# Attention weights and values as one f32 matmul in place of three bf16 matmuls, in a transformer layer on eight cores

**Profiler page.** The page is one execution under the profiler, slowest core; times in us unless marked ns, Lnnn a source line. Parts: engine busy times, 40 slices in busy tenths (PEclk is TensorE's granted clock), DMA queues, the critical chain, the costliest instruction groups (busy, mean ns, idle before and its releaser), DMA issues.

```text
span 9061.7 us, 90556 instructions; the slowest of 8 cores (9020.4 to 9061.7 us)
## 1 busy us (share of the span) xinstructions
PE 4753.2 (52%) x23590; PEld 1999.1 (22%) x23590; DVE 5333.2 (59%) x12112; ACT 1591.5 (18%) x2602; POOL 81.0 (1%) x134
## 2 busy tenths in 40 slices
PE   0014457567575673447657576576443443443443
PEld 0002212122121221212212122121332332332332
DVE  5655567677676775557677677666434434334344
ACT  0000023233232330003323233232000000000000
POOL 0000000000000000000000000000000000000000
PEclk9996679789797896669879798787666566566666
DMA  7640000000000001100000000000343333333333
GB/s 269 218 132 31 28 7 1 5 2 1 5 1 2 2 1 40 33 17 1 2 5 1 5 1 2 2 1 6 79 82 72 79 82 72 79 80 74 79 79 70
DMA packets 837332, 396.57 MB, mean 44 GB/s; under 512 B 803939, under 2 KB 804067, under 8 KB 830692
## 3 DMA queue, kind: packets, MB, share of 16 engines
q1 hardware_dynamic: 827044, 353.00, 16.4%
q0 software_dynamic: 9792, 37.78, 1.1%
HBM read 352.95 MB, written 33.55 MB: 43 GB/s over the span
## 4 chain that ended last, share of the span: by engine, by line
DVE 48%; PE 24%; issue 12%; DVEq 8%; DMA 8%; ACT 1%; SPq 0%; ACTq 0%; POOLq 0%; POOL 0%
DVE w_lo L837 14%; DVE w_hi L834 9%; PE pb_av L468 4%; PE pb_av L669 3%; PE pf_d L1415 2%; PE pf_u L1242 2%; PE pf_g L1237 2%; PE pf_d L1242 2%; PE pf_d L1237 2%; DMA f_wd<-wdq 2%; PE pb_s L798 2%; DVE ln_lo L486 2%; DVE ln_hi L484 2%; PE pb_av L780 2%; DVE f_guq L1388 1%
## 5 line engine op out<-in xcount | busy, mean ns | idle before, releaser
L824 ACT ACTIVATE w<-pb_s,cbias 128x512 f32<-128x512 f32 x2048 | 1295.8, 684 | 1808.0 <-PE pb_s L798 1765.6
L837 DVE TENSOR_TENSOR w_lo<-w,w_hi 128x512 bf16<-128x512 f32 x2048 | 1416.9, 692 | 158.5 <-issue 6.0
L834 DVE CAST w_hi<-w 128x512 bf16<-128x512 f32 x2048 | 875.0, 427 | 437.9 <-issue 361.1
L1415 PE MATMUL pf_d<-f_guq,f_wd 128*128 128x256 bf16 x2048 | 302.9, 323 | 640.9 <-DVE f_guq L1388 542.9
L780 PE MATMUL pb_av<-w_hi,vB_hi 128*65 128x512 bf16 x1024 | 391.9, 383 | 432.2 <-DVEq L840 432.2
L798 PE MATMUL pb_s<-q_hi,h_hi 64*128 64x512 bf16 x2048 | 445.6, 402 | 71.8 <-ACT w L824 71.3
L780 PE MATMUL pb_av<-w_hi,vA_hi 128*65 128x512 bf16 x1024 | 418.3, 409 | 80.5 <-DVEq L840 80.5
L798 PE MATMUL pb_s<-q_lo,h_hi 64*128 64x512 bf16 x2048 | 436.6, 394 | 0.0
L798 PE MATMUL pb_s<-q_hi,h_lo 64*128 64x512 bf16 x2048 | 435.7, 393 | 0.0
L780 PE MATMUL pb_av<-w_hi,vA_lo 128*65 128x512 bf16 x1024 | 395.1, 386 | 0.0
L780 PE MATMUL pb_av<-w_lo,vA_hi 128*65 128x512 bf16 x1024 | 394.9, 386 | 0.0
(11 more groups left out here) (225 smaller groups left out, 7042.4 us busy)
## 6 DMA issues: line engine op xcount, KB each, us to landing
f_wg<-wgq SPq DMA_DIRECT2D x256, 256.0 KB, 3.3
f_wu<-wuq SPq DMA_DIRECT2D x256, 256.0 KB, 3.9
f_wd<-wdq SPq DMA_DIRECT2D x64, 1024.0 KB, 8.2
wraw<-wgT SPq DMA_DIRECT2D x16, 2048.0 KB, 10.4
wraw<-wuT SPq DMA_DIRECT2D x16, 2048.0 KB, 11.0
wraw<-wdT SPq DMA_DIRECT2D x64, 512.0 KB, 4.7
xa<-x_full SPq DMA_DIRECT2D x64, 512.0 KB, 3.3
x_tm<-x_full SPq DMA_DIRECT2D x16, 512.0 KB, 13.5
```

Of the source, the lines that this page charges most:

```text
L824: a_e.inc(sc.activation(w32[:, slot:slot + 512], pb_s[hidx][:, 0:512], AFT.Exp, bias=cbias[:, hidx:hidx + 1], scale=1.0 / 64))
L834: v.tensor_copy(w_hi[:, slot:slot + 512], w32[:, slot:slot + 512])
L837: v.tensor_tensor(w_lo[:, slot:slot + 512], w32[:, slot:slot + 512], w_hi[:, slot:slot + 512], ALU.subtract)
L1415: last = te.matmul(pd[:, 0:FSC], f_wd[:, (ec % 2) * 4096 + ic * 128:(ec % 2) * 4096 + (ic + 1) * 128], f_guq[:, ic * FSC:(ic + 1) * FSC], ...
```

**Starting point.**

| what | value |
|---|---|
| median of 2 runs | 9,053.5 us (9,045.3 to 9,061.8) |
| the profiled execution's own time, and its span | 9,063.3 us, 9,061.7 us |
| TensorE (PE) busy | 4,753.2 us, 52% |
| VectorE (DVE) busy | 5,333.2 us, 59% |
| ScalarE (ACT) busy | 1,591.5 us, 18% |
| chain that ended last | DVE 48%, PE 24%, issue 12% |
| of it: the split, lines 837 and 834 | 14% and 9% |
| mean granted TensorE clock, share of full speed | 0.76 |

**Computes.**

```python
h = jnp.einsum('bse,end->bsnd', x, proj_weight)
q = jnp.einsum('bsnd,ndh->bsnh', h, attn_weight)
scores = jnp.einsum('bsnh,brnh->bsnr', q, h) / head_dim
w = jax.nn.softmax(scores, axis=-1)
v = jnp.einsum('brnd,ndh->brnh', h, value_weight)
attn_out = jnp.einsum('bsnr,brnh->bsnh', w, v)
return attn_out.reshape(b, s, -1) @ out_w.T + out_b
```

**Change tried.**

`vA` and `vB` hold V in f32 instead of in bf16 halves, the split of `w32` is gone with its semaphore `v_w`, and each head's three bf16 matmuls are one matmul of f32 operands. What waited for the split now waits for the exponential (`a_e`), and the exponential waits for the value matmuls that read its buffer (`t_av`).

```diff
-        vA_hi = asb("vA_hi", [128, NRC * 65], BF16)
-        vA_lo = asb("vA_lo", [128, NRC * 65], BF16)
-        vB_hi = asb("vB_hi", [128, NRC * 65], BF16)
-        vB_lo = asb("vB_lo", [128, NRC * 65], BF16)
+        vA = asb("vA", [128, NRC * 65], F32)
+        vB = asb("vB", [128, NRC * 65], F32)
...
-                    for (hp, vh, vl) in ((0, vA_hi, vA_lo), (64, vB_hi, vB_lo)):
+                    for (hp, vb) in ((0, vA), (64, vB)):
                         pav = pb_av[(0 if hp == 0 else 2) + rc % 2]
-                        v.tensor_copy(vh[:, o:o + 64], pav[:, 0:64])
-                        v.memset(vh[:, o + 64:o + 65], 1.0)
-                        v.drain()
-                        v.tensor_tensor(vl[:, o:o + 64], pav[:, 0:64],
-                                        vh[:, o:o + 64], ALU.subtract)
-                        v.memset(vl[:, o + 64:o + 65], 0.0)
+                        v.tensor_copy(vb[:, o:o + 64], pav[:, 0:64])
+                        v.memset(vb[:, o + 64:o + 65], 1.0)
                     v_ve.inc(v.drain())
...
                         for hidx in range(2):
-                            v_w.w(te, bvw + 2 * rc + hidx + 1)
+                            a_e.w(te, bae + 2 * rc + hidx + 1)
...
-                            for k, (vv, ww) in enumerate(
-                                    ((vh, w_hi), (vh, w_lo), (vl, w_hi))):
-                                last = te.matmul(
-                                    pb_av[2 + hidx][0:65, 0:512],
-                                    vv[:, o:o + 65],
-                                    ww[:, wofs:wofs + 512],
-                                    start=(rc == 0 and k == 0),
-                                    stop=(rc == NRC - 1 and k == 2))
+                            last = te.matmul(
+                                pb_av[2 + hidx][0:65, 0:512],
+                                vb[:, o:o + 65],
+                                w32[:, wofs:wofs + 512],
+                                start=(rc == 0), stop=(rc == NRC - 1))
                         t_av.inc(last)
...
                             if rc >= 2:
-                                v_w.w(sc, bvw + 2 * rc - 2)
-                            elif bvw > 0:
-                                v_w.w(sc, bvw + 2 * rc - 2)
+                                t_av.w(sc, btav + rc - 1)
+                            elif btav > 0:
+                                t_av.w(sc, btav + rc - 1)
...
-                @blk.vector
-                def _(v):
-                    for rc in range(NRC):
-                        for hidx in range(2):
-                            a_e.w(v, bae + 2 * rc + hidx + 1)
-                            slot = (2 * (rc % 2) + hidx) * 512
-                            v.tensor_copy(w_hi[:, slot:slot + 512],
-                                          w32[:, slot:slot + 512])
-                            v.drain()
-                            v.tensor_tensor(w_lo[:, slot:slot + 512],
-                                            w32[:, slot:slot + 512],
-                                            w_hi[:, slot:slot + 512], ALU.subtract)
-                            v_w.inc(v.drain())
```

More of the change, by code:

```diff
@@ L562, in emit_attention @@
             (aw_f, vw_f, ow_f, aw_hi, aw_lo, vw_hi, vw_lo, ow_hi, ow_lo,
-             q_hi, q_lo, w32, w_hi, w_lo, mq_t, cbias, csc, crow,
+             q_hi, q_lo, w32, mq_t, cbias, csc, crow,
              attn_tm, attn_hi, attn_lo, rr_t, rhib, fbA_t, fbB_t, attnB_s) = T
@@ L775, in emit_av @@
                             wofs = (2 * (rc % 2) + hidx) * 512
-                            vh, vl = [(vA_hi, vA_lo), (vB_hi, vB_lo)][hidx]
+                            vb = [vA, vB][hidx]
                             o = rc * 65
-                            for k, (vv, ww) in enumerate(
-                                    ((vh, w_hi), (vh, w_lo), (vl, w_hi))):
-                                last = te.matmul(
-                                    pb_av[2 + hidx][0:65, 0:512],
-                                    vv[:, o:o + 65],
-                                    ww[:, wofs:wofs + 512],
-                                    start=(rc == 0 and k == 0),
-                                    stop=(rc == NRC - 1 and k == 2))
+                            last = te.matmul(
[3 more added lines that the diff above has]
+                                start=(rc == 0), stop=(rc == NRC - 1))
                         t_av.inc(last)
@@ L934, in build_program @@
                      bsb("w32", [128, 4 * 512], F32),
-                     bsb("w_hi", [128, 4 * 512], BF16),
-                     bsb("w_lo", [128, 4 * 512], BF16),
                      bsb("mq_t", [128, 1], F32), bsb("cbias", [128, 2], F32),
```

**Estimate beforehand.** The prediction took TensorE to bound the attention loop at 3.0 us a step, about +250 us; -110 us at block starts and -120 us in building V left about +20 us: 9,080 us, range 8,850 to 9,350.

**Outcome.** New time over old: 0.956, so faster.

The changed kernel is faster. Its median over 12 runs is 8,722.5 us (8,627.6 to 9,057.4), against 9,062.1 us of the kernel before (10 runs, 9,042.5 to 9,089.6). The ratio is 0.956, 95% interval 0.953 to 0.960. The spread of the 12 runs is wide: in five of them the cores of one die had a lower mean granted clock, down to 0.72 where the others had 0.76, and the ratio leaves those runs out. In the profiled execution core 5, whose granted clock stayed at 0.50 and 1.00 all through the attention, went from 9,061.7 to 8,625.1 us, 436.6 us less.

A forecast was written before the change was run, and what follows sets the result against it.

The forecast's parts named there:

- TensorE's step: Attention loop: six bf16 score matmuls at 0.215 us plus two f32 value matmuls at 0.85 make 3.0 us, about +250 us.
- The f32 matmul: Attention-value matmuls in the loop: 512 f32 columns take about 0.85 us, scaled from transposes of 128 columns 0.21 us apart.
- the way to a faster kernel: Attention loop: transposes perhaps ran at the lower clock; f32 then costs 0.43 us, step 2.2 us, kernel near 8,400; chance 0.2.
- the 230 us that it lets come back: Savings outside the loop's step: -110 us at the query blocks' starts and -120 us in building V.
- What comes back at the block starts: Starts of 32 query blocks: first value matmul no longer waits for a split; 3 to 4 us a block, -110 us.
- The building of V: Building V, 1.18 us per key tile: two subtractions and drains fall away, 0.45 to 0.5 us, -120 us over 256 tiles.
- The way to slower: Attention loop: f32 weight loads stand bare before each value matmul, +0.37 us a step, 9,450 us; chance of slower 0.32.
- The clock: Attention loop: TensorE keeps the clock it had before the change, because it is busier.

**Why the prediction was wrong.**

The prediction was 9,080 us, about no change, with a range of 8,850 to 9,350 us and a chance of 0.2 for faster; the kernel became faster by 4.4%. The main cause: VectorE's split of the exponentials, 1.38 us a head, had paced the attention loop at 2.76 us a step; with it gone TensorE paces the loop at 2.62 us. VectorE also paced the building of V, 1.18 us a key tile, now 0.57 us. The 32 query blocks lost 247.6 us, and eight buildings of V about 165 us (the seven between head pairs 144.3 us), of 436.6 us in all on one core; of the rest about 16 us lie in the stretch up to the first block, beside its building of V, and have no cause shown here. With the split alone put back on VectorE, unread, the step was 2.76 us again and the ratio to the kernel before 0.979 instead of 0.956; with VectorE's old work put back into the building of V alone it was 0.974. Together the two returned about 365 of the 395 us that 0.956 stands for.

**TensorE's step: the term that was mis-sized.** The prediction counted twelve bf16 matmuls a step before, 0.215 us apart, as 2.58 us, and six and two f32 ones after as 3.0 us: +250 us over 1,024 steps. Measured: 2.62 us, 0.14 us less than the 2.76 before, -143 us; that one term is about 393 us off. Its error is the scores, counted one after another. A score matmul contracts over 64 rows; head A lies on one half of the array's rows and head B on the other, and six score matmuls take three slots of 0.215 us, 0.65 us and not 1.29 us. Two changes a step between scores and values, which the prediction did not count, took 0.25 us of that back: 3.0 - 0.65 + 0.25 is about 2.6 us. So before, TensorE needed about 2.2 us a step: with the subtraction for w_lo left out and all its matmuls in place, steps took 2.18 to 2.36 us. When the two heads' scores were torn apart, with the same matmuls, the step went from 2.62 to 3.51 us. The trace before already showed the pairs, in rows of two matmuls (marked x2) that lasted 0.4 us, as one did; the prediction read the spacing from value matmuls, which use all rows, and gave it to all twelve. The page "TensorEngine Tiling (Array Packing)" of the Trainium skill, under Key Properties, says that different tiles can load weights and multiply in parallel; the trace agrees, with starts 0.01 us apart.

**The f32 matmul: right, by a reading that did not hold.** The prediction took 0.85 us for 512 columns. Measured: two passes of 0.43 us, so 0.86 us, or four bf16 matmuls of 0.215 us. But it was scaled from transposes of 128 columns 0.21 us apart, and these ran at a granted clock of 0.50, while the loop runs at 1.00. At 1.00 the same transposes started 0.11 us apart, which scales to 0.44 us. So an f32 matmul costs about twice as much per column as an f32 transpose at the same clock, and this factor cancelled that of the clock: the right price was luck. The prediction had named the lower clock as the way to a faster kernel (0.43 us a matmul, a step of 2.2 us, 8,400 us); the clock was as it feared, and the price still did not fall. Its 8,400 us does not follow from its own terms either: 0.56 us less over 1,024 steps, and the 230 us that it lets come back, make about 8,250 us. The page "FP8 and Floating Point Precision" of the Trainium skill, under TensorE Precision Notes, gives true FP32 as four passes through the array. The trace agrees for the matmul: 0.86 / 0.215 = 4.

**What comes back at the block starts: right in size, half of it in another place.** Forecast -110 us, all at the starts of the blocks. Of the blocks' 247.6 us the step explains 143; 104 us are left. About 62 us of them lie at the starts: in the 24 blocks with an output projection the first value matmul came earlier, by 2.4 us in the median, in the other eight it did not. About 39 us lie at the blocks' ends, which the prediction did not name: there the last key tile's value matmuls no longer wait for a split, and follow those before them by 1.77 us and not by 2.65 us.

**The building of V: right in kind, low in size.** Forecast -120 us, measured about -165: a key tile lost 0.61 us and not 0.45 to 0.5. With the drain, the subtraction and the second memset of each head put back, a key tile took 1.18 us again; which of the three the forecast priced too low is not shown.

**The way to slower** (f32 weight loads bare before each matmul, +0.37 us a step) did not happen. From the start of the first f32 matmul of a step to that of the second it is 0.91 us, of which 0.86 us are its passes: at most 0.05 us a step can be a bare weight load between them.

**The clock.** The prediction expected TensorE to keep its clock because it is busier. On core 5 the loop ran at 1.00, apart from at most 5.7 us of a block at 0.50. On the slowest core of the profiled execution, core 1, the granted clock was 0.81 in parts of the attention, and that core took 8,747.4 us where core 5 took 8,625.1 us.

**What to carry to other kernels.**

Before an engine is called close behind the one that paces a loop, add up its step from the starts of all its kinds of instruction, not from one kind times the count: matmuls on different halves of the array's rows can share a slot, and a timeline row that merges two matmuls (x2) and lasts no longer than one shows it. A matmul in f32 in place of three in bf16 cost a third more TensorE time for that product here (four slots for three), and it paid because the split that it saved stood on the engine that paced the loop. The gain lies in VectorE's work and not in the f32 matmul: the kernel before with its bf16 matmuls kept and only the subtraction for w_lo left out, which costs the result its low half of w, took 8,500 us, less than the changed kernel. When a price is taken from another stage, compare the granted clock of the two stages first.

**What the runs showed of the hardware that was not expected.**

**Later instructions start beside earlier ones.** In program order the three score matmuls of head A come before the three of head B. In the trace the two heads' matmuls of one kind start 0.01 us apart, and those of the next kind 0.22 us later. So B's first started ahead of A's second: here, where the two heads lie on different rows of the array, the order of starts is not the program's. Putting A's value matmuls between the two broke it and cost 0.89 us a step, 0.24 us of it for two more changes between scores and values.

**A change between scores and values costs time.** In the loop after, three score slots of 0.215 us and two f32 matmuls of 0.86 us make 2.37 us; the step is 2.62 us, so two changes cost 0.25 us, and with four changes a step the total grew by another 0.24 us. The page "TensorEngine Tiling (Array Packing)" of the Trainium skill, under Key Properties, says that a change of tiling mode drains TensorE; the cost measured here, about 0.12 us a change, agrees with that, but no run shows that it is a drain.

**In the faster loop the granted clock fell in places.** On core 1 of the profiled run after the change the granted clock fell from 1.00 to 0.81 within a block in which TensorE had not been idle (busy times by stretch; the columns are the stretch, its length, busy times of PE, PEld, DVE, ACT and POOL, the granted clock, and the DMA's share and rate):

```profile
2556.00:2589.00 33.00, 33.00 (x129) 8.83 (x126) 0.00 (x0) 15.96 (x26) 0.00 (x0) 1.00 0.00 0
2591.00:2600.00 9.00, 9.00 (x30) 2.08 (x28) 0.00 (x0) 3.66 (x6) 0.00 (x0) 0.81 0.00 0
```

0.81 is neither of the two levels of 1.2 and 2.4 GHz (0.50 and 1.00), and in the trace of the kernel before no core shows it. The step there was 3.16 us instead of 2.62 us (timeline of TensorE, core 1, scores to scores):

```profile
2592.91 0.44 PE L789 MATMUL pb_s<-q_hi,h_hi 64*128 64x512 bf16 x2
...
2596.07 0.44 PE L789 MATMUL pb_s<-q_hi,h_hi 64*128 64x512 bf16 x2
```

That core took 8,747.4 us where core 5 took 8,625.1 us. A loop that TensorE paces pays such a stretch almost in full: 3.16 / 2.62 is 1.21, and 1.00 / 0.81 is 1.23. In one run of the changed kernel four cores at a mean granted clock of 0.73 took 8,906 to 8,964 us, beside 8,591 to 8,631 us of the four at 0.76 to 0.77; in one run of the kernel before, paced by VectorE, four cores at 0.735 to 0.739 took 9,082 to 9,119 us, beside 9,036 to 9,044 us at 0.76. The page "TensorE: Matmul & The Clock Gate" of the Trainium skill, Part 1, tells of a peak-current limit that takes the whole die to 13/16 of the clock, 0.8125. The level agrees with this trace, the extent does not: cores 2 and 3 of the same die had a mean granted clock of 0.76, as core 5 on the other die had, and cores 0 and 1 had 0.75, with 0.81 for about 730 us each. What sets it off was not tried here.
